# Two subtractions of the bf16 split of x B go from VectorE to GpSimd, by way of a copy in SBUF

## What was changed

ACT makes one more copy of each block: x B from PSUM to SBUF in f32 (`xB_blk`). Both subtractions are made by POOL, the first from that copy. PE's next block waits for `xB_taken` in place of `hi_cast` and `r1_made`. DVE's two steps are gone. `r1_blk` and the new `xB_blk` have one buffer each.

```diff
-        r1_blk = pre.take(XJ * F, f32)
+        xB_blk, r1_blk = [pre.take(XJ * F, f32) for _ in range(2)]
...
 # ACT, in cast_hi(b), behind the cast of the high part
+                if b > 0:
+                    act.wait_ge(s["r1_made"], b)
+                act.activation(xB_blk[0:n, :], slot[1][0:n, 1, :], ACT.Copy).then_inc(s["xB_taken"], 1)
...
 # POOL, ahead of its wait for flag_known
+            for b in range(XB):
+                n = xb_rows(b)
+                parts = x3_blk[b % 2][0:n, :, :]
+                r1 = r1_blk[0:n, :].rearrange("p (j f) -> p j f", f=F)
+                pool.wait_ge(s["xB_taken"], b + 1)
+                if b > 0:
+                    pool.wait_ge(s["lo_made"], b)
+                pool.tensor_tensor(r1, xB_blk[0:n, :].rearrange("p (j f) -> p j f", f=F), parts[:, :, 0:F], ALU.subtract).then_inc(s["r1_made"], 1)
+                pool.wait_ge(s["mid_cast"], b + 1)
+                pool.tensor_tensor(parts[:, :, 2 * F:F3], r1, parts[:, :, F:2 * F], ALU.subtract).then_inc(s["lo_made"], 1)
...
 # DVE, in its loop over the units
                 pick(u)
-                if 0 < u <= XB:
-                    split_2(u - 1)
                 if u > 0:
                     route(u - 1)
                 if u + 2 < U:
                     test_hi(u + 2)
-                if u < XB:
-                    split_1(u)
...
 # PE, in make_base(b), ahead of the products
                     pe.wait_ge(s["base_taken"], b)
-                    pe.wait_ge(s["hi_cast"], b)
-                    pe.wait_ge(s["r1_made"], b)
+                    pe.wait_ge(s["xB_taken"], b)
```

More of the change, by code:

```diff
@@ L242, in gnn_program @@
                  "flag_ready flag_summed flag_known rows_ready wT_made wT_taken w_made w_taken dve_made edges_ready "
-                 "x_turned xT_taken base_made base_taken constant_added hi_cast r1_made mid_cast lo_made OH_ready R_made R_taken Q_made Q_added ranks_taken route_ready T_made T_taken decoded lo_ready lo_laid lo_taken dm_ready sv_made spills_ready "
+                 "x_turned xT_taken base_made base_taken constant_added hi_cast xB_taken r1_made mid_cast lo_made OH_ready R_made R_taken Q_made Q_added ranks_taken route_ready T_made T_taken decoded lo_ready lo_laid lo_taken dm_ready sv_made spills_ready "
                  "rows_stored wins_loaded numbers_ready rare_ready rare_loaded W_ready L_ready Ld_ready Lsp_ready gathered xg_ready ones_set "
@@ L756, in test_hi @@
                 nc.vector.tensor_tensor(OH[u % 4][0:EP, :, :, :], spread2(two_chunks(hi, u), H), tbl(iota2h[0:EP, :, :]), ALU.is_equal).then_inc(s["OH_ready"], 1)
[L758 to L769, removed]
             def pick(u):
@@ L1173, in lay_slab @@
                 pe.wait_ge(s["xT_taken"], min(US * (k + 1) + 3, XB))
-                for n in ("base_taken", "hi_cast", "r1_made"):
+                for n in ("base_taken", "xB_taken"):
                     pe.wait_ge(s[n], min(US * (k + 1) + 2, XB))
```

## What the kernel has to compute

```python
row, col = edge_index[0], edge_index[1]            # src, dst
h_self  = x @ W_lin + b_lin
msg_sum = segment_sum(x[col] @ W_msg + b_msg, row)
counts  = segment_sum(ones, row)
h_agg   = msg_sum / maximum(counts, 1.0)[:, None]
h = relu(concatenate([h_self, h_agg], axis=1) @ W_upd + b_upd)
out = _layernorm(x + h)
```

## Where the time went without the edit

| | |
|---|---|
| time, median of 3 runs | 1554.66 us (1552.75 to 1555.84) |
| profiled execution: its own time, and its span | 1553.46 us, 1551.7 us |
| busy over the span: PE, DVE, ACT, POOL | 79%, 63%, 43%, 37% |
| busy in 210 to 230 us: PE, DVE, ACT, POOL | 18.68, 19.69, 6.52, 0.00 of 20 us |
| L763 (`split_1`), full blocks: count, mean | 24, 684 ns |
| L769 (`split_2`), full blocks: count, mean | 24, 684 ns |
| L462, ACT's cast from PSUM, full blocks: count, mean | 24, 597 ns |
| granted clock of TensorE, 170 to 250 us | 1.00 |

### Profiler output for the unedited kernel

The page is one execution under the profiler, slowest core; times in us unless marked ns, Lnnn a source line. Parts: engine busy times, 40 slices in busy tenths (PEclk is TensorE's granted clock), DMA queues, the critical chain, the costliest instruction groups (busy, mean ns, idle before and its releaser), DMA issues. The chain is left out here.

```text
span 1551.7 us, 39770 instructions
## 1 busy us (share of the span) xinstructions
PE 1220.8 (79%) x15696; PEld 701.6 (45%) x15696; DVE 977.4 (63%) x2456; ACT 672.9 (43%) x973; POOL 571.8 (37%) x603
## 2 busy tenths in 40 slices
PE   2869898879537888888888877888887888888876
PEld 2858888868513333333333333333333333333333
DVE  7999999999642555555545555554555555544545
ACT  0313333101014555555554555555555555555554
POOL 2000000000055555455555555545555544545440
PEclk9979998989658999999999999999999999999998
DMA  6223232133233333444444333344444442344420
GB/s 97 80 73 105 91 118 74 57 105 86 88 101 95 92 108 117 123 126 126 123 128 126 104 100 107 118 122 124 124 124 131 128 123 80 98 120 125 119 68 12
DMA packets 123624, 161.63 MB, mean 104 GB/s; under 512 B 33850, under 2 KB 91879, under 8 KB 123366
## 3 DMA queue, kind: packets, MB, share of 16 engines
q1 hardware_dynamic: 94332, 101.17, 20.9%
q0 software_dynamic: 27824, 57.15, 13.9%
q10 hardware_dynamic: 1290, 0.78, 0.2%
HBM read 135.84 MB, written 23.21 MB: 102 GB/s over the span
## 5 line engine op out<-in xcount | busy, mean ns | idle before, releaser
L546 ACT ACTIVATE big<-slot 128x768 bf16<-128x768 f32 x750 | 571.6, 809 | 536.5 <-PE slot L1251 413.9
L1251 PE MATMUL slot<-big 128*128 128x384 bf16 x2300 | 474.9, 333 | 171.2 <-ACT big L546 120.0
L611 POOL DMA_INDIRECT big<-x,dst_at x500 | 485.6, 971 | 286.0 <-issue 108.4
L915 DVE TENSOR_SCALAR big<-big,iota_k 128x512 bf16<-128x512 f16 x575 | 198.5, 374 | 517.1 <-PE slot L1251 346.8
L1251 PEld LDWEIGHTS slot<-big 128*128 128x128 bf16 x2300 | 185.7, 98 | 448.1 <-issue 257.8
L1265 PE MATMUL acc<-big 32*128 32x385 bf16 x6000 | 330.8, 331 | 17.6 <-issue 17.4
L1265 PEld LDWEIGHTS acc<-big 32*128 32x128 bf16 x6000 | 131.8, 94 | 192.1 <-issue 141.9
L1276 PE MATMUL acc<-big 32*128 32x385 bf16 x2000 | 145.3, 336 | 19.0 <-issue 19.0
L925 DVE TENSOR_TENSOR big<-col_lo,iota_lo 128x512 bf16<-128x512 f16 x375 | 156.3, 417 | 0.0
L605 POOL MEMSET big<- 128x4 bf16 x6 | 0.3, 96 | 422.7 <-issue 422.7
L615 POOL DMA_INDIRECT big<-x,sp_i x75 | 72.0, 959 | 221.5 <-PE acc L1288 177.1
(11 more groups left out here) (150 smaller groups left out, 787.5 us busy)
## 6 DMA issues: line engine op xcount, KB each, us to landing
big<-rows SPq DMA_DIRECT2D x25, 1920.0 KB
big<-in_x SPq DMA_DIRECT2D x48, 256.0 KB, 3.1
x<-big SPq DMA_DIRECT2D x24, 384.0 KB, 2.6
big<-x,dst_at POOLq DMA_INDIRECT x500
base<-big SPq DMA_DIRECT2D x24, 256.0 KB, 2.5
big<-x SPq DMA_DIRECT2D x32, 192.0 KB, 2.4
big<-base SPq DMA_DIRECT2D x24, 256.0 KB
out<-big SPq DMA_DIRECT2D x24, 256.0 KB
```

The lines of the kernel that those rows point to most:

```text
L546: act.activation(xg[n % NX][:, :, 0:F3], slot[n % 2][:, :, 0:F3], ACT.Copy).then_inc(s["xg_ready"], 1)
L611: pool.indirect_dma_start(out=xg_d[:, c, 0:F3], out_offset=None, in_=x3_dram, in_offset=bass.IndirectOffsetOnAxis(ap=dst_at[:, q, c:c + 1] ...
L915: last = nc.vector.tensor_scalar(W[R_ % NW_][:, k, :].rearrange("p (c h n) -> p c h n", c=4, h=4), brow[q % NB].rearrange("p (h c n) -> p ...
L1251: ins = nc.tensor.matmul(slot[n % 2][:, j, 0:F3], W[R_ % NW_][:, k, (c % 4) * P:(c % 4 + 1) * P], xwin[:, win_at(c) + k, :], start=k == 0, ...
```

## Expected

VectorE was taken to set the sorting pace, standing still during GpSimd's subtractions: 7.39 + 2.4 - 0.4 = 9.4 us a unit, 0.64 more, 15 us over 24 units. Predicted 1570 us, 8 times in 10 between 1538 and 1590.

## On the chip

The edit cost 1.4% of the run time.

The kernel after the change takes 1574.36 us (median of 10 runs, 1569.96 to 1576.74) where the kernel before took 1550.21 us in the same comparison (1547.62 to 1556.6). The ratio is 1.0144, with an interval of 1.0126 to 1.0161: slower by 1.4%, some 22 us. The profiled span grew from 1551.7 to 1573.4 us.

The account below looks back on a forecast made before the run.

Parts of the forecast that it names:

- GpSimd and VectorE shutting each other out: Sorting stage: VectorE stands still while GpSimd's two subtractions a block read SBUF, carried over from setup selects; slower given 0.62.
- The unit: Sorting with one x block: 7.39 + 2.4 - 0.4 = 9.4 us a unit, 0.64 us more than before.
- What VectorE is rid of: Sorting unit: two subtractions of 0.68 us each leave VectorE, 8.76 - 1.37 = 7.39 us.
- What a subtraction costs VectorE: Sorting unit: each GpSimd subtraction of 512 elements stops VectorE 1.2 us, at most near 1.4; 2.4 us for both.
- What falls beside one-input work: Sorting unit: some 0.4 us of GpSimd's subtractions falls beside VectorE's reductions and one-input steps and costs nothing.
- The sum: Sorting stage: 0.64 us more a unit over 24 units, 15 us lost.
- The other side: Sorting stage: GpSimd finds gaps, TensorE's 8.12 us a unit sets the pace, 15 us gained, about 1540 us; faster given 0.32.

## Review

### Why the direction and the size came out, and which steps missed

The forecast was 1570 us for 1574.36 measured, and slower, as it came out. It rested on GpSimd and VectorE shutting each other out, and on a loss of 15 us over the units of the sorting stage. The mechanism was right. The size came near partly by luck, because errors cancelled and a cost that the forecast didn't have made up a part of the 22 us.

**The main cause is that GpSimd's subtractions and VectorE's instructions shut each other out.** A product of VectorE over 125x4000 elements took 2.23 us before and 3.19 us when a subtraction of GpSimd was under way, 0.96 us more, and GpSimd's subtraction took up to 3.11 us where it takes 1.16 us at its shortest. With the same subtractions back on VectorE, the first reading the same SBUF copy, the product was at 2.235 us on average again. With GpSimd only writing (two iotas and a memset of 512 elements a block, and no reads), it stayed at 2.237 us, and the kernel was 1.1% faster than the original. A third reading subtraction per block moved the last product of the sorting stage 19.5 us later. So it is GpSimd's reading that stops these instructions. This step of the forecast was right: it had been drawn from the setup, where two selects of GpSimd ended 0.14 us behind VectorE instructions, and carried over to instructions with two inputs, which the rows had not shown. The Trainium skill, page "SBUF — State Buffer", section "Who interferes with whom", says that a VectorE instruction with two SBUF inputs contends with a GpSimd instruction that reads SBUF and not with one that only writes it; the traces agree on both halves (3.19 us against 2.24 us).

**The unit.** Forecast was 9.4 us for a unit of sorting with its block of x; 9.48 or 9.49 us is what it took most often. But three of its terms were off, by 0.17 us too little, 0.48 too much and 0.4 too little, and cancelled to 0.1 us. That the unit came out is luck:

- *What VectorE is rid of.* For the two subtractions that leave VectorE the forecast took 2 x 0.68 = 1.37 us from 8.76. A row's duration is not what it adds to the engine's time: in the kernel before, the first subtraction starts at 208.45 us and the next instruction at 209.05, 0.60 us later. Units without a block took 7.56 us, 1.20 us less than 8.76, and not 7.39.
- *What a subtraction costs VectorE.* 0.96 us where it holds up one instruction, not 1.2. The forecast took 1.2 under an upper bound of 1.4 us, and that bound came from one iota of 2048 elements in 5.54 us; an iota of 512 took 0.56 us when it was run, so that row didn't scale. The Trainium skill, page "GPSIMD Engine Reference", section "3.1 Elementwise — side-by-side cycle accounting", measured about 2.6 cycles an element for a two-input add; by its 4497 ns for 2048 elements, 512 would be an estimated 1.1 us, and the shortest one here took 1.16 us.
- *What falls beside one-input work.* The forecast let 0.4 us go by unpaid. In the commonest unit nothing did: 7.56 + 2 x 0.96 = 9.48 us is the measured pace to the hundredth. Some units took 8.51 us, one stop only (7.56 + 0.96), but the unit behind such a one took 10.05, in which even an instruction with one input stood still; the two together save 0.4 us, where GpSimd's subtraction ran beside the reduction from PSUM.

**The sum.** Forecast were 15 us of loss over the units; the last product of the sorting stage started 16.2 us later (413.38 for 397.17). Of these, some 3.2 us belong to the next point (so much earlier the last product starts with the dropped wait of TensorE put back); the other 13.0 us are, per block, 1.20 us less work and 1.72 us of standing still.

Together: the stage's end moved by 19.1 us, of which 5.5 go with the stops (3.2 of them already ahead of the last product) and about 13.6 with the engines' shutting each other out. The rest of the 22 us, some 3, lies in the second stage and stays unexplained; single profiles differ there by more than that. With the wait put back the total fell by 2.3 us only, with intervals that overlap, so the 5.5 us are shown for the stage and not for the whole time.

**The other side was priced wrong.** For a GpSimd that disturbs nobody, the forecast was a gain of 15 us and 8.12 us a unit, TensorE's pace, 8.76 less the 0.64 us that it was seen waiting. With GpSimd only writing, a unit took 7.73 us. TensorE's rows stretch beside a wait: behind a wait of 0.64 us the 40 bin products took 2.06 us to the next group and began 1.25 us after the turning of x did; without the wait it was 1.87 and 0.44 us, so 1.0 us was to be had (8.76 - 1.0 = 7.76). There the last product of the sorting stage started 24.6 us earlier than in the original (372.53 for 397.17), and the stage ended 21.7 us earlier; the same two stops stand between. The total fell by some 16 us, and where the rest went was not taken apart. So the 15 us of that forecast came near by luck.

### What to carry to other kernels

Where VectorE sets the pace with instructions over two SBUF inputs, giving reading work to GpSimd didn't relieve it: each subtraction took 0.60 us off VectorE and cost it 0.96 us of standing still where it held up one instruction. What GpSimd only wrote was free beside these instructions, though not beside casts (0.90 us for 0.48). And price an instruction by the distance from its start to the next start on its engine, not by its duration, and check after any change in TensorE's instruction count where a long run of small products now stops.

### What the runs showed of the hardware

- A reading subtraction of GpSimd and VectorE's instructions over two SBUF inputs take turns by whole instructions, in both directions: GpSimd's subtraction ended 1.0 us behind the end of the VectorE instruction that it had started beside, and VectorE's next one was 0.96 us longer. A reduction that reads PSUM was not lengthened (355 ns for 358 on average), whereas a one-input f16 instruction over 125x40 elements was, 0.74 us for 0.18. Both can be seen in the kernel after the change behind one product (ended 230.50):

```profile
227.30 3.20 DVE L780 TENSOR_TENSOR big<-big 125x4000 f16<-125x4000 f16 x1
...
229.14 2.37 POOL L606 TENSOR_TENSOR big<-big 128x512 bf16<-128x512 f32 x1 [0.74 <-ACT big L471]
...
230.42 0.35 DVE L790 TENSOR_REDUCE big<-acc 125x40 f16<-125x200 f32 x1
230.81 0.74 DVE L795 TENSOR_SCALAR big<-big 125x40 f16<-125x40 f16 x1
```

- The 125x4000 f16 comparison (L771) was stretched seldom (2281 ns on average for 2235) and the product behind it often (2707 ns): the second subtraction mostly began during the comparison, and VectorE's next instruction paid.
- GpSimd's writes left two-input instructions alone, but beside casts of 100x640 elements both grew: a cast took 0.90 us for 0.48, an iota 1.23 us for 0.56.
- The same 320 small products of TensorE took from 415.06 to 423.3 us in the kernel before, and from 430.46 to 441.7 us in the kernel after (on another chip; 11.1 us on the first chip too), at the same granted clock of 0.50, that is 1.2 GHz, by where the stops fell.
